# Sums and counts side by side in one array, added by one VectorE instruction

### What is the reference?

```python
h = jnp.maximum(_layernorm(x), 0.0)
msg = jax.nn.relu(h[src] @ W1a.T) @ W1b.T
sums = jax.ops.segment_sum(msg, dst, num_segments=n)
cnt = jax.ops.segment_sum(jnp.ones((msg.shape[0], 1)), dst, num_segments=n)
agg = layer_norm(sums / jnp.maximum(cnt, 1.0), ln1_g, ln1_b)
fx = layer_norm(h + (h - agg) * w, ln2_g, ln2_b)
out = x + jax.nn.relu(jnp.concatenate([fx, agg], axis=1) @ W2a.T) @ W2b.T
```

### Which lines change?

The two arrays become one with an axis of two, sums and counts, and the counts are kept on all 128 partitions (each partition holds the same counts). The matmul that makes a chunk's counts has 128 columns of ones as weights instead of one, and the dense part's count column is copied 128 times wide before it is placed. In PSUM the counts lie right behind the sums, so each pair of additions, copies and clearings is one instruction, and the semaphore of the counts goes.

```diff
-        acc = part(nodes, 0, 2, WIDTH)
-        cnt = part(nodes, 2 * WIDTH, 2, WIDTH)[0:1, :, :]
+        both = nodes[:, 0:4 * WIDTH].rearrange("p (s k n) -> p s k n", s=2, k=2)
+        acc, cnt = both[:, :, 0, :], both[0:1, :, 1, :]
...
-        psC = [ps[0:1, q, WIN:2 * WIN] for q in range(2)]
+        psC = [ps[:, q, WIN:2 * WIN] for q in range(2)]
+        psSC = [ps[:, q, 0:2 * WIN].rearrange("p (k n) -> p k n", k=2) for q in range(2)]
...
                 if s >= 2:
                     pe.wait_ge(sums_set, added["chunk", s - 2])
-                    pe.wait_ge(cnts_set, added["chunk", s - 2])
-                nc.tensor.matmul(psC[s % 2], ones[:, 0:1], hot_sum[:, s % 4, :], start=True, stop=True)
+                nc.tensor.matmul(psC[s % 2], ones[:, :], hot_sum[:, s % 4, :], start=True, stop=True)
...
-                nc.tensor.matmul(pDc, d_sum[:, D:D + 1], spot[:, :], start=True, stop=True).then_inc(d_turned, 1)
+                nc.tensor.matmul(pDc, d_sum[:, D:2 * D], spot[:, :], start=True, stop=True).then_inc(d_turned, 1)
...
                 dve.wait_ge(sums_set, count - 1)
-                nc.vector.tensor_tensor(acc[:, side, ds(at, WIN)], acc[:, side, ds(at, WIN)], psS[s % 2],
+                nc.vector.tensor_tensor(both[:, side, :, ds(at, WIN)], both[:, side, :, ds(at, WIN)], psSC[s % 2],
                                         ALU.add).then_inc(sums_set, 1)
-                dve.wait_ge(cnts_set, count - 1)
-                nc.vector.tensor_tensor(cnt[:, side, ds(at, WIN)], cnt[:, side, ds(at, WIN)], psC[s % 2],
-                                        ALU.add).then_inc(cnts_set, 1)
...
-                nc.vector.tensor_copy(d_sum[:, D:D + 1], psD[:, 3 * D:3 * D + 1]).then_inc(d_summed, 1)
+                nc.vector.tensor_copy(d_sum[:, D:2 * D], psD[:, 3 * D:3 * D + 1].broadcast_to([DCOL, D])).then_inc(d_summed, 1)
...
-                nc.vector.tensor_tensor(acc[:, side, ds(at, P)], acc[:, side, ds(at, P)], pD, ALU.add).then_inc(sums_set, 1)
-                dve.wait_ge(cnts_set, count - 1)
-                nc.vector.tensor_tensor(cnt[:, side, ds(at, P)], cnt[:, side, ds(at, P)], pDc, ALU.add).then_inc(cnts_set, 1)
+                nc.vector.tensor_tensor(both[:, side, :, ds(at, P)], both[:, side, :, ds(at, P)], pDD,
+                                        ALU.add).then_inc(sums_set, 1)
...
-                nc.vector.tensor_copy(acc[:, 1 - side, 0:WIDTH - gone], acc[:, side, gone:WIDTH]).then_inc(sums_set, 1)
-                nc.vector.memset(acc[:, 1 - side, WIDTH - gone:WIDTH], 0.0).then_inc(sums_set, 1)
-                dve.wait_ge(cnts_set, count)
-                nc.vector.tensor_copy(cnt[:, 1 - side, 0:WIDTH - gone], cnt[:, side, gone:WIDTH]).then_inc(cnts_set, 1)
-                nc.vector.memset(cnt[:, 1 - side, WIDTH - gone:WIDTH], 0.0).then_inc(cnts_set, 1)
+                nc.vector.tensor_copy(both[:, 1 - side, :, 0:WIDTH - gone], both[:, side, :, gone:WIDTH]).then_inc(sums_set, 1)
+                nc.vector.memset(both[:, 1 - side, :, WIDTH - gone:WIDTH], 0.0).then_inc(sums_set, 1)
```

More of the change, by code:

```diff
@@ L264, in gnn_kernel @@
         mv3 = sb("mv3", [P, 4, 2])
-        d_sum = sb("d_sum", [DCOL, D + 1])
+        d_sum = sb("d_sum", [DCOL, 2 * D])
         spot = sb("spot", [DCOL, P])
@@ L283, in gnn_kernel @@
         pCnt = [ps[:, bank, 256:257] for bank in (5, 6, 2, 3)]
-        pEh, pEr, pD, pDc = ps[:, 7, 0:P], ps[:, 7, P:2 * P], ps[:, 7, 2 * P:3 * P], ps[0:1, 7, 3 * P:4 * P]
+        pEh, pEr, pD, pDc = (ps[:, 7, i * P:(i + 1) * P] for i in range(4))
+        pDD = ps[:, 7, 2 * P:4 * P].rearrange("p (k n) -> p k n", k=2)
         src_pad, dst_pad, x_pad = sem("src_pad"), sem("dst_pad"), sem("x_pad")
@@ L307, in gnn_kernel @@
         hot_made, hot_ready, chunk_used = sem("hot_made"), sem("hot_ready"), sem("chunk_used")
-        sums_set, cnts_set = sem("sums_set"), sem("cnts_set")
+        sums_set = sem("sums_set")
         xn_in = [sem(f"xn_in{i}") for i in range(4)]
@@ L603, in turn_raw @@
                     pe.wait_ge(sums_set, added["dense", g // 2 - 1])
-                    pe.wait_ge(cnts_set, added["dense", g // 2 - 1])
                 nc.tensor.transpose(pEh, e_h[:, :], ident[:, :]).then_inc(e_turned, 1)
@@ L678, in _ @@
                             pe.wait_ge(sums_set, count)
-                            pe.wait_ge(cnts_set, count)
                             at = t * P - first
@@ L1231, in _ @@
                     ready_counts(s)
-                nc.vector.memset(acc[:, :, :], 0.0).then_inc(sums_set, 1)
-                nc.vector.memset(cnt[:, :, :], 0.0).then_inc(cnts_set, 1)
+                nc.vector.memset(both, 0.0).then_inc(sums_set, 1)
                 for b in range(NB):
```

### What did one profiled run look like?

One profiled execution on the slowest core, in us unless ns is written; L12 is line 12 of the kernel. 1 busy time (PEld: TensorE's weight loads), 2 busy tenths in 40 slices (PEclk: granted clock), 3 DMA queues, 4 the chain that ended last, 5 costly groups with the idle time before them and its releaser, 6 DMA issues.

```text
span 1729.1 us, 32963 instructions
## 1 busy us (share of the span) xinstructions
PE 1503.2 (87%) x10382; PEld 1200.8 (69%) x10382; DVE 1104.7 (64%) x4079; ACT 803.5 (46%) x1845; POOL 1289.2 (75%) x1310
## 2 busy tenths in 40 slices
PE   4625999999998898898999899989988998999897
PEld 3514777777777777777777777767777777777676
DVE  6796666666665666666666566666666666666654
ACT  4745444444444444444444444444444444444442
POOL 7766777777777777777777777777777777777773
PEclk8957999999999999999999999999999999999996
DMA  8711222222222222222222222222222222222221
GB/s 225 217 34 35 55 61 58 62 63 58 62 61 60 60 62 59 60 62 58 62 60 61 61 57 62 62 57 61 62 61 59 61 62 59 62 62 62 58 60 40
DMA packets 101554, 115.09 MB, mean 67 GB/s; under 512 B 26566, under 2 KB 80570, under 8 KB 101386
## 3 DMA queue, kind: packets, MB, share of 16 engines
q0 software_dynamic: 41632, 85.35, 19.1%
q1 hardware_dynamic: 59754, 27.67, 5.9%
HBM read 100.10 MB, written 12.82 MB: 65 GB/s over the span
## 4 chain that ended last, share of the span: by engine, by line
POOL 66%; issue 21%; DVE 6%; PE 5%; ACT 1%; DMA 0%; DVEq 0%; SPq 0%; ACTq 0%
POOL gh L476 66%; PE ps L648 1%; PE ps L534 1%; DVE blocks L1061 1%; DVE mem L1100 1%; DVE mem L1096 1%; DVE st L1032 0%; PE ps L624 0%; PE ps L525 0%; DMA gh<-in_src_dram 0%; ACT mem L790 0%; PE ps L508 0%; PE ps L636 0%; PE ps L584 0%; PE ps L598 0%
## 5 line engine op out<-in xcount | busy, mean ns | idle before, releaser
L476 POOL DMA_INDIRECT gh<-messages,idx x1230 | 1216.5, 989 | 390.7 <-issue 381.9
L648 PE MATMUL ps<-mem,blocks 128*120 128x385 bf16 x3528 | 780.8, 328 | 0.0
L803 ACT CAST blocks<-ps 128x600 bf16<-128x600 f32 (+1 forms) x720 | 465.9, 647 | 647.3 <-PE ps L636 641.3
L624 PEld LDWEIGHTS ps<-gh 128*128 128x128 f32 x2602 | 434.6, 191 | 185.7 <-DMA gh<-messages,idx 124.6
L624 PE MATMUL ps<-gh 128*128 128x64 f32 x2602 | 479.0, 266 | 60.6 <-DMA gh<-messages,idx 57.4
L648 PEld LDWEIGHTS ps<-mem,blocks 128*120 128x120 bf16 x3528 | 440.6, 134 | 53.9 <-issue 0.2
L636 PE MATMUL ps<-ones_hot 128*128 128x300 bf16 (+1 forms) x1440 | 302.7, 292 | 104.9 <-DVE ones_hot L1111 61.9
L1111 DVE TENSOR_SCALAR ones_hot<-iota_r,key_high 128x600 bf16<-128x600 f16 (+1 forms) x720 | 269.0, 378 | 14.5 <-PE ps L636 14.3
L636 PEld LDWEIGHTS ps<-ones_hot 128*128 128x128 bf16 x1440 | 128.5, 108 | 138.2 <-DVE ones_hot L1111 100.0
L1132 DVE TENSOR_TENSOR nodes<-nodes,ps 128x64 f32 x217 | 47.8, 220 | 204.5 <-PE ps L624 185.7
L1124 DVE TENSOR_REDUCE hot_sum<-gh 128x64 f32<-128x384 f32 (+1 forms) x217 | 172.6, 796 | 1.4
(11 more groups left out here) (189 smaller groups left out, 1743.3 us busy)
## 6 DMA issues: line engine op xcount, KB each, us to landing
gh<-messages,idx POOLq DMA_INDIRECT x1230, 2.5
nodes<-in_x_dram SPq DMA_DIRECT2D x95, 64.0 KB
out_dram<-nodes SPq DMA_DIRECT2D x95, 64.0 KB
mem<-in_x_dram SPq DMA_DIRECT2D x13, 448.0 KB
messages<-mem SPq DMA_DIRECT2D x12, 448.0 KB, 3.3
mem<-in_x_dram,idx POOLq DMA_INDIRECT x61
messages<-blocks SPq DMA_DIRECT2D x2, 448.0 KB, 3.0
gh<-in_src_dram SPq DMA_DIRECT2D x1, 768.0 KB
```

What stands on the lines that cost most here:

```text
L476: return nc.gpsimd.indirect_dma_start(out=gat[:, s % 4, k * D:(k + 1) * D], out_offset=None, in_=table, in_offset=bass.IndirectOffsetOnAxi ...
L624: last = nc.tensor.matmul(psS[s % 2], gat[:, s % 4, k * D:(k + 1) * D], hot[:, s % 4, k, :], start=k == 0, stop=k == n - 1)
L648: last = nc.tensor.matmul(psD, A[:, int(h), hi - HIS[h][0], :], parts[:, hi, 0:3 * D + 1], start=hi == 0, stop=hi == NT - 1)
L803: nc.scalar.copy(A[:, h, 0:2 * n, j * DWIN:(j + 1) * DWIN].rearrange("p (b i) c -> p b i c", b=2), psA[:, :, 0:n * DWIN].rearrange("p b (i ...
```

### How long did it take before?

| | us |
|---|---|
| median of three runs | 1730.86 |
| the profiled execution's own time | 1730.89 |
| its span | 1729.1 |
| busy: TensorE, its weight loads | 1503.2, 1200.8 |
| busy: GpSimd, VectorE, ScalarE | 1289.2, 1104.7, 803.5 |
| first and last start of a gather from the messages | 103.9, 1702.1 |
| TensorE busy in the 400 us from 400 to 800 | 365.39 |
| VectorE busy in the same 400 us | 253.58 |

### What happened to the run time?

Faster: a run takes 1.2% less time than it did.

The change makes the kernel faster: 1711.39 us, the median of six runs (1706.76 to 1713.43), against 1730.88 us, the median of six runs of the kernel before. The ratio is 0.9884, with a 95% interval of 0.9868 to 0.99; 1.2% or 19.5 us are gone. The profiled execution took 1713.34 us, its span is 1711.5 us, against 1729.1.

The account below looks back on a forecast made before the run. GpSimd's gathers and their issue were taken as the bound. VectorE's some 40 us saved lay off the path and TensorE's 48 us were absorbed, so the path's sum was about zero: 1729.5 us, between 1722 and 1737.

Parts of the forecast that it names:

- The change leaves the gathers alone: GpSimd's gathers, which bound the stretch where the change acts, were taken to be untouched; only VectorE and TensorE time would change.
- none of it on the path: VectorE gives up some 40 us of 1,105, claimed to lie wholly off the path that sets the end.
- the wait in front of the gathers (issue and 8.8 us of others): GpSimd's 390.7 us idle before gathers: 381.9 us read as issue, 8.8 us left for any other wait.
- GpSimd is never really held up: From first gather at 103.9 us to last at 1702.1 us, consumers of its rows were said never really to delay GpSimd.
- VectorE's saving: Chunk additions 31 us, dense additions 10 us, slidings perhaps 4 us, wider count column about as much back: some 40 us.
- TensorE's extra loads: Count matmul's weight loads grow from one column to 128: 48 us, absorbed by TensorE waiting less for gathered rows.
- The prediction's way to the other side: TensorE's queue lacks slack in crowded chunks, part of 48 us stands, GpSimd waits for buffers: 1745 us; chance of slower 0.10.

### Why was the prediction wrong?

The kernel took 1711.39 us where 1729.5 were forecast. The main cause: GpSimd's gathers are held up less by VectorE's instructions. The 1,207 gathers from 150 us on take 1163.3 us in place of 1180.5, 17.2 us of the 17.6 by which the spans differ. They do because a chunk's addition, one instruction in place of two, lets VectorE's next instruction start 0.08 us earlier, so that the one-hot comparisons and the selection builds meet the gathers at other moments. Held-up time below is what gathers take over 0.942 us, the length of one that nothing disturbs.

**"The change leaves the gathers alone", and VectorE's time is "none of it on the path".** This step failed. The path is indeed the gathers, one after the other. But a gather's length is not its own: it takes 0.942 us when nothing disturbs it, and more when VectorE runs certain instructions at its start. The one-hot comparison, which has two operands in SBUF, and the two selection builds account for 23.7 and 19.6 of the 43.5 us of held-up time in the kernel before, for 13.2 and 12.7 of 26.4 us in the kernel after. The longest gather after the first 150 us, 1.98 us in the kernel before, stood beside the sliding's copies and clearings. The row of the kernel before showed it, a mean of 989 ns over 1,230 gathers where most took 0.94: some 55 us in which something held them, the first 150 us included. The prediction read the wait in front of the gathers (issue and 8.8 us of others) and not their length, and so concluded that GpSimd is never really held up.

**That it is the chunk's addition, and the place, is shown by undoing.** With the chunk's addition alone split in two again the kernel took 1731.13 us, as before the change; with the dense addition and the sliding split again, and the chunk's merged, 1710.57 us. A spare addition that nobody uses, in front of the chunk's, brought 1726.74 us. It is not VectorE's amount of work in proportion: without the count reduction, with 155 us less of it, the kernel took 1718.69 us, 7.3 us more; with longer selection builds, and VectorE 85 us busier, it took 1711.02 us. And the same instructions in two other orders, the builds ahead of the comparison or the comparison two gathers later, took 1721.70 and 1722.95 us. In each of these the gathers' own time moved with the kernel's: 1177.7, 1162.0, 1178.1, 1172.6, 1161.4, 1175.6 and 1176.1 us, in this order, against 1163.3. One run did not separate amount from place: a spare reduction behind the comparison, which was to leave most of the gain, took 1724.60 us.

**How much of the gain is the change's own is open.** In the two other orders the changed kernel was still 10.2 and 11.7 us faster than the unchanged one in the same order; in the order that was timed, 19.5 us. So about half hangs on an order in which the merged addition happens to fall well. Why the other half remains was not tried further; in the first of the other orders most of the 6.3 us by which the held-up times differ lie beside the sliding (6.7 us in the unchanged kernel, 1.3 in the changed one). That the comparison holds gathers was shown by replacing it: made by six shorter instructions of one operand in SBUF, its share of the held-up time fell from 13.2 to 1.5 us, and the changed kernel took 1706.75 us. That the two meet at a port is argued; no run shows the port itself.

**VectorE's saving was sized right by its lines, and too large by its busy time.** Some 40 of 1,105 us busy were forecast. By the groups of lines it is 38 us: 93.1 to 62.5 us for the chunks, 20.1 to 15.2 for the dense additions, 47.9 to 40.9 for the sliding, and 4.8 us back for the wider count column. Since neighbouring instructions overlap in the trace, VectorE's busy time fell by only 10.4 us, 1104.7 to 1094.3. The larger mistake was what the saving is worth.

**TensorE's extra loads cost nothing, as forecast.** The count matmul's loads grew from 18.6 to 77.4 us, 59 us where 48 were forecast, and the waits for gathered rows hardly moved (124.6 to 124.1 us on the loads). The prediction's way to the other side, 1745 us because GpSimd waits for buffers that TensorE frees late, did not come: with the wide matmul alone put into the kernel before it took 1728.87 us. After the first wait for a buffer, no gather of either kernel waited for one longer than 0.3 us.

**The first 150 us gave nothing.** There 23 gathers, which run beside the preparation, became 11.4 us shorter, and the wait for the first free buffer 12.6 us longer.

### What carries over to other kernels?

Where a kernel's path is a row of GpSimd's indirect gathers, read not only what they wait for but what one takes, mean against median: here 989 against 944 ns, times 1,230, is 55 us that another engine makes. Then look which VectorE instructions run at the start of the long ones: here the comparison of two operands in SBUF, the wide selection builds, and the sliding's copies and clearings. These are the ones to make rarer or of another form, before anything that only saves VectorE time. There is a limit to it: with both the comparison and the wide builds in another form the held-up time fell to 7.2 us, but VectorE, busy 75% of the span, then set the end, and the kernel took 1724.31 us. And a gain or loss of one per cent from a change of VectorE's queue in such a kernel should be tried in a second order of the queue, since the place alone moved the time by 10 us.

### What did the runs show of the hardware?

A gather of 128 rows is sensitive at one moment, some 0.12 us after its start: a comparison of two operands in SBUF that was begun before the gather and still runs then holds it, and the gather ends 0.82 us after the comparison. One that begins 0.1 to 0.2 us after the gather's start does not (median 0.002 us over 85 cases), unless it follows directly behind a selection build that already held the gather; then the gather waits for both. The Trainium skill's page "SBUF — State Buffer", section "Who interferes with whom", says that the order of issue decides who blocks. The comparison bears that out here.

An instruction on VectorE of no use to anyone, 0.13 us in its queue, cost 15 us in 217 chunks, 0.07 us each; and leaving 0.7 us of work out of each chunk cost 7 us more. Neither can be read from the busy time of VectorE.
